# Multiplications of a tile of ones in the drain of a pipelined back end

**Profile.** The page is one execution under the profiler, slowest core; times in us unless marked ns, Lnnn a source line. Parts: engine busy times, 40 slices in busy tenths (PEclk is TensorE's granted clock), DMA queues, the critical chain, the costliest instruction groups (busy, mean ns, idle before and its releaser), DMA issues. The chain is left out here.

```text
span 958.7 us, 11721 instructions
## 1 busy us (share of the span) xinstructions
PE 861.5 (90%) x3956; PEld 541.7 (57%) x3956; DVE 566.8 (59%) x980; ACT 339.2 (35%) x560; POOL 229.5 (24%) x306
## 2 busy tenths in 40 slices
PE   7889999998579999989999987896989899999986
PEld 5534444443368888878886444642755555565442
DVE  4677777762578999955652017264535667756552
ACT  2556666663232222233421123400243333333310
POOL 3544455510222221212210002002201122322111
PEclk9989999998589999999999899897989999999997
DMA  8684444300222232224219100000440111110000
GB/s 237 219 283 147 165 158 163 103 1 1 94 89 88 90 114 103 66 96 145 88 44 349 30 0 1 1 0 1 99 130 23 26 44 44 34 31 26 12 11 23
DMA packets 33589, 81.00 MB, mean 84 GB/s; under 512 B 7106, under 2 KB 13124, under 8 KB 30692
## 3 DMA queue, kind: packets, MB, share of 16 engines
q1 hardware_dynamic: 30640, 76.72, 24.6%
q10 hardware_dynamic: 2900, 3.66, 1.2%
HBM read 62.92 MB, written 2.10 MB: 68 GB/s over the span
## 5 line engine op out<-in xcount | busy, mean ns | idle before, releaser
L505 DVE TENSOR_REDUCE mx<-ps 128x4 f32<-128x512 f32 x128 | 84.2, 685 | 39.5 <-PE ps L354 38.8
L844 POOL TENSOR_TENSOR RW<-RW,RB 128x1024 f32<-128x1024 f32 (+1 forms) x28 | 53.2, 1899 | 189.6 <-DMA RB<-in_base 189.6
L454 ACT ACTIVATE PT<-ps 128x512 f32<-128x512 f32 x128 | 73.1, 597 | 49.6 <-PE ps L375 49.1
L874 PE MATMUL ps<-XH,WH 128*128 128x512 f32 x224 | 69.8, 394 | 5.7 <-DVE WLO L864 5.7
L855 ACT ACTIVATE WH<-RB 128x1024 fp32r<-128x1024 f32 (+1 forms) x28 | 23.7, 846 | 143.1 <-DVE RB L861 105.5
L1947 ACT ACTIVATE PT<-ps 128x512 f32<-128x512 f32 x64 | 38.2, 597 | 99.4 <-PE ps L1832 98.6
L874 PE MATMUL ps<-XLO,WH 128*128 128x512 f32 x224 | 69.5, 391 | 0.0
L874 PE MATMUL ps<-XH,WLO 128*128 128x512 f32 x224 | 69.4, 391 | 0.0
L375 PE MATMUL ps<-Q,KB 128*128 128x512 f32 x128 | 65.1, 528 | 4.6 <-ACT Q L458 2.6
L354 PE MATMUL ps<-KB,Q 96*128 96x512 f32 x128 | 56.9, 460 | 11.3 <-DVE mx L505 7.8
L864 DVE TENSOR_TENSOR WLO<-RB,WH 128x1024 fp32r<-128x1024 f32 (+1 forms) x28 | 31.0, 1109 | 45.5 <-ACT WH L855 45.5
(11 more groups left out here) (307 smaller groups left out, 1779.3 us busy)
## 6 DMA issues: line engine op xcount, KB each, us to landing
SW<-in_w SPq DMA_DIRECT2D x7, 1536.0 KB, 6.6
SB<-in_base SPq DMA_DIRECT2D x7, 1536.0 KB, 9.9
Q<-QH SPq DMA_DIRECT2D x120, 64.0 KB, 2.0
RW<-in_w SPq DMA_DIRECT2D x14, 512.0 KB, 3.7
RB<-in_base SPq DMA_DIRECT2D x14, 512.0 KB, 4.5
Q<-QL SPq DMA_DIRECT2D x60, 64.0 KB, 2.0
RW<-in_w SPq DMA_DIRECT2D x14, 256.0 KB, 2.9
RB<-in_base SPq DMA_DIRECT2D x14, 256.0 KB, 3.3
```

What stands on the lines that cost most here:

```text
L454: nc.scalar.activation(s.PT[:, j % DEPTH, :], ps[:, 2 + j % 2, :], ACT.Exp, scale=SCALE).then_inc(exp_done, 1)
L505: nc.vector.tensor_reduce(s.mx[:, q, g, 0:HL], ps[:, j % 2, :].rearrange("p (h k) -> p h k", h=HL), AX.X, ALU.max).then_inc(s_taken, 1)
L844: nc.gpsimd.tensor_tensor(part(s.RW, first, p), part(s.RW, first, p), part(s.RB, first, p), ALU.subtract).then_inc(diff_done, 1)
L874: last = nc.tensor.matmul(ps[:, 4 * p + 2 * m + h, :], w[:, p, m, c * P:(c + 1) * P], x[:, c, 4 * h:4 * h + 4, :].rearrange("p b t -> p (b ...
```

**Old kernel.**

- time, median of 3 runs: 960.02 us (958.56 to 960.46)
- profiled execution, own time: 960.93 us
- profiled execution, span: 958.7 us
- TensorE matmul busy: 861.5 us (90%)
- VectorE busy: 566.8 us (59%)
- ScalarE busy: 339.2 us (35%)
- mean granted TensorE clock: 0.943

**Computes.**

```python
# layer 2: 32-head attention on ctx, then a routed feed-forward
x = x + softmax(q @ k.T / 4) @ v @ Wo
y = LN(x) @ W_base.T + b_base + sum_e alpha_e * 2 * (LN(x) @ A_e.T @ B_e.T)
x = x + y
# layer 3: attention on ctx without weights, then a dense layer
x = x + softmax(LN(x) @ ctx.T) @ ctx
out = x + LN(x) @ W3.T + bias
```

**Change tried.** A new function multiplies the 128x128 tile of ones with itself, `n` times, into a bank of PSUM. TensorE calls it at three places of its loop: in pass 10 with 3 ahead of the dense layer, in passes 8 and 9 with 4 ahead of the transpose of E (L1900), and in pass 9 with 10 (0 in pass 8) ahead of the four transposes of kind E. The products wait for no semaphore and raise none, and nothing reads what they write.

```diff
+    def pe_keep(pe, n):
+
+        for _ in range(n):
+            nc.tensor.matmul(ps[:, T_BANK, 0:P], s.ones[:, :], s.ones[:, :], start=True, stop=True)
+
     def pe_turn(pe, kind, b):
...
                 if E_:
+                    if b == NB + 2:
+                        pe_keep(pe, 3)
                     pe_dense(pe, b - 3)
...
                 if D_:
+                    if b >= NB:
+                        pe_keep(pe, 4)
                     pe_turn_e(pe, b - 2)
...
                 if D_:
+                    if b >= NB:
+                        pe_keep(pe, (0, 10)[b - NB])
                     pe_turn(pe, "E", b - 2)
```

**After the run.** Faster: a run takes 0.52% less time than it did.

| | before | after |
|---|---|---|
| time, median of 7 runs each | 960.02 us (956.10 to 960.72) | 954.46 us (953.70 to 955.12) |
| ratio to before, 95% interval | | 0.9948 (0.9934 to 0.9963) |
| span of the profiled execution | 958.7 us | 951.8 us |
| its mean granted clock | 0.943 | 0.957 |

The kernel became 0.5% faster. Lines of the kernel after lie five lower in the file: L1917 is the old L1912, L1910 the old L1905, L1900 the old L1895, L1905 the old L1900, L1782 the old L1777. The new multiplications are L1776.

A forecast was written before the change was run, and what follows sets the result against it. TensorE, alternating with short work of other engines, was taken to set the end, its idle waits costing the clock. Gains of 3.0, 0.5 and 1.5 less 0.2 us give 4.8: 960.0 becomes 955.2 us, range 953.5 to 957.7.

The forecast's parts named there:

- two places: In the drain, the clock falls to 1.2 GHz behind idle stretches of 3.34 us and 1.69 us (at 923.44).
- The closing product: Last product, L1912, behind the 3.34 us wait: gains 3.0 us if the clock stays at 2.4 GHz.
- The four transposes of 128x128 ahead of it: L1777, behind 3.34 us idle before the last product: 1.11 us, to gain about 0.5 us at 2.4 GHz.
- The stretch behind the first filled wait: Behind the 1.69 us idle at 923.44: gains about 1.5 us, 0.8 in L1905, the rest estimated for its neighbours.
- The added work was to delay the path: Second turn of E: four end within 0.1 us of the wait; three delay the last product about 0.1; 0.2 us together.
- the 0.26 to 0.29 assumed: Cost in us of one added multiplication, taken from L1895, where four products of that size need 1.16 us.
- The three ahead of the closing product: Three multiplications before the last product take 0.8 us against a wait of 0.69 us, delaying it about 0.1 us.
- The sum: Whole gain in the drain: 3.0, 0.5 and 1.5 us less 0.2 us of delay, 4.8 us.
- The strongest rival: Clock falls anyway; ten products take 5.4 us, outlast the last long wait by 2.0 us; about 963 us; slower 0.05.

**Why the prediction was right.**

The main cause of the gain is the granted clock of TensorE in the drain, the last passes of the pipeline, in which no new block comes. The forecast was that idle waits there cost the clock in two places, and that multiplications put into the waits keep it. In the profiles they keep it at 2.4 GHz through waits in which or behind which it fell to 1.2 GHz before, and the products behind the waits, which set the end, take little more than half the time: the closing product took 3.70 us instead of 6.66, at a granted clock of 1.00 instead of 0.55. With the same multiplications cut to one column each the kernel took 959.78 us, against 959.51 us before the change (median of 29 runs), and the closing product was back at 6.46 us.

Point by point, what was forecast and what the traces show:

- The closing product was to gain 3.0 us: 6.66 us became 3.70 us, so 2.96.
- The four transposes of 128x128 ahead of it were to gain 0.5 us: 1.11 us became 0.66 us, so 0.45.
- The stretch behind the first filled wait, from transposes to the base product, was to gain 1.5 us. From the product that opens the drain to the base product (L1880, now L1885) it was 928.08 - 917.16 = 10.92 us and is 924.53 - 915.20 = 9.33 us, so 1.6.
- The added work was to delay the path by 0.2 us and did so by nothing that can be seen. Ten products take 2.40 us, 0.24 us each, less than the 0.26 to 0.29 assumed. The three ahead of the closing product were expected to need 0.1 us more than the wait of 0.69 us. They start at 944.08 us and end at 944.91, within 0.03 us of ScalarE's copy (from 944.28 us, 0.60 long), which the product has to wait for too, and the product starts at 944.93 us.
- The sum was 4.8 us, the drain gives 4.9 us (41.5 us became 36.6), and the medians differ by 5.6 us, with an interval (3.6 to 6.3 us, from the ratio's) that holds both. The predicted 955.2 us stands against 954.46 us.

In the profiles the two long waits divide the gain as forecast: with the ten products in the last wait alone the kernel took 955.46 us and its drain was 3.4 us shorter, and with the first four alone it took 957.56 us, a time not clear of noise (ratio 0.9971 to 1.0003), and its drain was 1.5 us shorter.

The forecast gave no gain to the four products in the second wait of the drain (pass 9, ahead of the transpose of E) nor to the three ahead of the closing product; they were only a small price. That was too simple. With these seven left out the kernel took 957.21 us, and in the profiled run the clock fell behind the unfilled wait of 1.06 us, which made one product take 2.08 us instead of 1.12. In the profiled run before the change, and with the first four alone, the clock stayed through that same wait. The Trainium skill says in "TensorE: Matmul & The Clock Gate", section "What's actually happening", that the moment at which the clock rises at the start varies between runs of one kernel. These traces show such a variation for a fall: 2.08 us in one and 1.12 us in another, behind the same TensorE program.

What the short fillings are worth is not settled. Of the 2.75 us by which the time grew without them, the profiles place 1.0 us in the drain. And the kernel with the ten alone, which lacks them as well, took 955.46 us, only 1.0 us more than the whole change; no run explains why the first four and the ten together, without the short fillings, were not faster than the ten alone. Whether the three ahead of the closing product are needed by themselves was not tried.

The strongest rival, that the clock falls all the same and the added work then outlasts its waits, did not come about. Its closest trace is that of the kernel without the short fillings, in which the ten began at the lower clock: they took 3.13 us, not 5.4, because the clock rose while they ran, and ended 0.42 us before the wait did. With one column each, ten products took 3.42 us at a falling clock and filled the wait to its end.

**What to carry to other kernels.**

Where TensorE alternates with other engines on the path to the end, look at the granted clock in the waits and at the same product before and after them; the products that ran at the lower clock behind a wait of 3.34 us cost 3.4 us more than at the full one (2.96 and 0.45), as much as the wait itself. Work that nobody reads can hold the clock and costs nothing that can be seen if it ends before the wait does; here products of 128 columns held it and products of one column did not. One profile in which the clock survived a short wait does not show that it always does: of four profiles with the wait of 1.06 us empty, one lost the clock there. Filling the short waits cost nothing here, and how much it gained is open.

**What the runs showed of the hardware.**

Two things were not expected. First, a product of one column is nearly as long as one of 128 columns when each loads its own weights (four in a row took 0.95 us, against 1.06), and yet it did not hold the clock. The records of the four added products in the first wait, by source line (durations in ns, least, median, most; records overlap), in the one-column kernel and then in the kernel after, both at a clock of 1.00:

```profile
L1776 PE MATMUL ps<-ones x8: 169/250/251, 919.5 to 920.2; 128*128 128x1 f32 x8
```

```profile
L1776 PE MATMUL ps<-ones x8: 275/275/275, 919.6 to 920.4; 128*128 128x128 f32 x8
```

The weight loads of these records are the same in both (median 192 ns), so in these two kernels neither they nor the busy share of the profile tell whether the clock will stay. Second, in one execution the clock fell behind idle stretches of 0.69 and 1.06 us, during the next one, of 0.37 us, or just before it (0.98 in the 0.69 us from 940.38 us on, then 0.50), while in three other profiles with the same idle stretches it stayed at 1.00.
